# Routed experts: the upper half tile's weights moved by transfers on SyncE's queue in place of VectorE and ScalarE copies

### What is the reference?

```python
normed = layernorm(x) * ln_gamma + ln_beta
gates, top_i = softmax(top_k(softmax(normed @ router_w.T), 2))
for e in range(8):                                   # gate_up_w[e]: 1536 x 256, down_w[e]: 256 x 768
    gate, up = split(normed @ gate_up_w[e].T)
    out += comb[:, e] * ((silu(gate) * up) @ down_w[e].T)
out += swiglu(normed, shared_gate_up_w, shared_down_w)
```

### What does the change do?

The nine copies of a tile become nine transfers on SyncE's queue, SBUF to SBUF, 256 KB each (128 partitions of 2 KB), whose source is addressed by a register that SyncE loads. The semaphore of the gate/up copies is split in three, one for each part, and counts 16 a transfer. TensorE waits once for a part, ahead of the first product of its upper half, where it waited for each chunk. Two semaphores (`wide_bias`, `comb1`) go, and others serve in their place.

```diff
+            def upper_gate_up(i, off):
+                for j in range(PARTS):
+                    if not is_int(i, 0):
+                        after(sp, s.gu_done, PARTS * (i.n - 1) + j + 1)
+                    for k in range(KC):
+                        sp.dma_start(wt[j * KC + k][:, :], gu_part(off, k, j)).then_inc((s.wt_gu_0, s.wt_gu_1, s.wt_gu_2)[j], 16)
+
+            def upper_down(i, off):
+                after(sp, s.down_done, i.n)
+                for q in range(FC0 // 2):
+                    sp.dma_start(wt[PARTS * KC + q][:, :], dn_pair(off, q)).then_inc(s.wt_dn, 16)
+
+            after(sp, s.tile_off, 1)
+            after(sp, s.rows_stored, 16 * NB)
+            after(sp, s.sh_up_done, PIECES)
+            after(sp, s.experts_in, 16 * NE)
+            first = offset(sp, beat(0, 0), 1)
+            upper_gate_up(beat(0, 0), first)
+            upper_down(beat(0, 0), first)
             after(sp, s.x1s_ready, NB)
             sp.dma_start(wx, wx_d).then_inc(s.wx_in, 16)
...
+            def loads_and_store(i, nxt):
+
+                off = offset(sp, nxt, 1)
+                upper_gate_up(nxt, off)
+                store_result(i)
+                upper_down(nxt, off)
+
             with sp.Fori(0, STEPS // 2 - 1, 1) as j:
                 for k in range(2):
-                    store_result(beat(j, k))
-            for n in range(STEPS - 2, STEPS):
-                store_result(beat(0, n))
+                    loads_and_store(beat(j, k), beat(j, k + 1))
+            loads_and_store(beat(0, STEPS - 2), beat(0, STEPS - 1))
+            store_result(beat(0, STEPS - 1))
...
-            def upper_down(i):
-
-                off = offset(act, i, 1)
-                after(act, s.down_done, i.n)
-                for q in range(FC0 // 2):
-                    copy(wt[PARTS * KC + q][:, :], dn_pair(off, q)).then_inc(s.wt_dn, 1)
...
                 if not is_int(i, 0):
                     result(Beat(i.n - 1, 1 - i.half, i.pair - 1 + i.half))
-                    upper_down(i)
...
-            def upper_gate_up(off, j):
-
-                for k in range(KC):
-                    nc.vector.tensor_copy(wt[j * KC + k][:, :], gu_part(off, k, j)).then_inc(s.wt_gu, 1)
...
                     for k in range(KC):
                         mm(bank(j, rows=ROWS0), xgT[:, k * P:k * P + ROWS0], gu_part(off, k, j), start=k == 0, stop=k == KC - 1)
-                        after(pe, s.wt_gu, PARTS * KC * i.n + j * KC + k + 1)
+                        if k == 0:
+                            after(pe, (s.wt_gu_0, s.wt_gu_1, s.wt_gu_2)[j], 16 * KC * (i.n + 1))
                         last = mm(bank(j)[ROWS0:P], xgT[:, k * P + ROWS0:(k + 1) * P], wt[j * KC + k][:, :], start=k == 0, stop=k == KC - 1)
...
-                after(pe, s.wt_dn, FC0 // 2 * (i.n + 1))
+                after(pe, s.wt_dn, 16 * (FC0 // 2) * (i.n + 1))
```

More of the change, by code:

```diff
@@ L129 @@
 sh_up_done sh_silu sh_hid sh_down_done x1s_ready
-xg_even xg_odd xg_transposed xgT_ready wt_gu wt_dn gu_done silu_done h_ready h_transposed hT_first hT_second down_done y_copied y_even y_odd
-wx_in wide_bias w_transposed wn_ready m_done m_ready rows_of_bias
+xg_even xg_odd xg_transposed xgT_ready wt_gu_0 wt_gu_1 wt_gu_2 wt_dn gu_done silu_done h_ready h_transposed hT_first hT_second down_done y_copied y_even y_odd
+wx_in w_transposed wn_ready m_done m_ready rows_of_bias
 cx_0 cx_1 cx_2 cx_3
-comb1 x2_ready moments3 rstd3 xn3_ready xn3_transposed xn3T_ready
+x2_ready moments3 rstd3 xn3_ready xn3_transposed xn3T_ready
 cn_done cn_ready qk_done qkT_ready score_done score_max neg_max p_ready p_recip p_transposed pT_ready
@@ L708, in _ @@
             after(act, s.tile_off, 1)
-            after(act, s.experts_in, 16 * NE)
-            upper_down(beat(0, 0))
             run_tiles(act, tile)
@@ L1031, in next_rows @@
                 nc.vector.tensor_copy(xgT[:, :], bank(6, KC * P)).then_inc(s.xgT_ready, 1)
-            def upper_gate_up(off, j):
-                for k in range(KC):
-                    nc.vector.tensor_copy(wt[j * KC + k][:, :], gu_part(off, k, j)).then_inc(s.wt_gu, 1)
             def tile(i):
-                if not is_int(i, STEPS - 1):
-                    off = offset(dve, step_of(i, 1), 1)
                 for j in range(PARTS):
@@ L1043, in tile @@
                     tt(h_sb[:, j * C:(j + 1) * C], h_sb[:, j * C:(j + 1) * C], bank(j, C, at=C), ALU.mult).then_inc(s.h_ready, 1)
-                    if not is_int(i, STEPS - 1):
-                        upper_gate_up(off, j)
                 if not is_int(i, STEPS - 1):
@@ L1052, in _ @@
             after(dve, s.rows_stored, 16 * NB)
[L1053 to L1056, removed]
             next_rows(beat(0, 0))
@@ L1060, in _ @@
             after(dve, s.rows_in, 64)
-            nc.vector.tensor_copy(split(wide_b, KC), each(bx[:, :], TOK)).then_inc(s.wide_bias, 1)
+            nc.vector.tensor_copy(split(wide_b, KC), each(bx[:, :], TOK)).then_inc(s.x1s_ready, 1)
             run_tiles(dve, tile)
@@ L1067, in combine @@
                 after(dve, gathered(n), 32)
-                nc.vector.scalar_tensor_tensor(row(x_sb, n), y[:, 0:C], tb["g1"][:, n:n + 1], row(x_sb, n),
-                                               ALU.mult, ALU.add).then_inc(s.comb1, 1)
-                dve.wait_ge(s.comb1, n + 1)
+                then(nc.vector.scalar_tensor_tensor(row(x_sb, n), y[:, 0:C], tb["g1"][:, n:n + 1], row(x_sb, n), ALU.mult, ALU.add))
                 nc.vector.scalar_tensor_tensor(row(x_sb, n), y[:, C:2 * C], tb["g2"][:, n:n + 1], row(x_sb, n),
@@ L1435, in products_of_weights @@
                 after(pe, s.wx_in, 16)
-                after(pe, s.wide_bias, 1)
+                after(pe, s.x1s_ready, NB + 1)
                 for m in range(KC):
```

### What did one profiled run look like?

How to read it: one execution, slowest core, us unless ns; L and a number is a source line. 1 busy time by engine, 2 the same in 40 slices (tenths; PEclk the granted TensorE clock), 3 DMA queues, 4 the chain that set the end, 5 groups by cost and what they waited for, 6 DMA issues and landing times.

```text
span 436.4 us, 8069 instructions
## 1 busy us (share of the span) xinstructions
PE 401.7 (92%) x2678; PEld 322.1 (74%) x2679; DVE 213.8 (49%) x575; ACT 137.9 (32%) x348; POOL 125.6 (29%) x149
## 2 busy tenths in 40 slices
PE   8898999969989999999999997779999889999991
PEld 7686888858636677667776655647887679999990
DVE  2869778867854554444544441326763601121211
ACT  1122323121113333433334335134553222234320
POOL 0336565541310000100001000676231067311131
PEclk9989999998899999999999999969999999999997
DMA  7998691007420000100000000359962117764000
GB/s 240 371 419 351 251 332 35 10 21 281 174 88 22 24 19 24 36 28 24 21 24 33 12 14 29 109 186 328 385 273 66 39 42 238 263 220 181 16 15 15
DMA packets 17686, 57.38 MB, mean 131 GB/s; under 512 B 3856, under 2 KB 9827, under 8 KB 14586
## 3 DMA queue, kind: packets, MB, share of 16 engines
q1 hardware_dynamic: 12062, 48.45, 30.3%
q0 software_dynamic: 3584, 5.59, 4.6%
q10 hardware_dynamic: 2012, 2.97, 2.0%
HBM read 52.23 MB, written 6.60 MB: 135 GB/s over the span
## 4 chain that ended last, share of the span: by engine, by line
PE 67%; DVE 15%; POOL 7%; issue 5%; ACT 3%; DMA 1%; POOLq 0%; DVEq 0%; ACTq 0%
PE psum L1376 15%; PE psum L1566 8%; PE psum L1555 8%; PE psum L1389 5%; PE psum L1378 5%; PE psum L1388 5%; POOL wres L553 4%; DVE wres L795 3%; PE psum L1189 2%; DVE work L795 2%; POOL wres L484 2%; PE psum L1399 2%; DVE kq_s L798 2%; PE psum L1510 2%; DVE kq_m L798 2%
## 5 line engine op out<-in xcount | busy, mean ns | idle before, releaser
L1376 PE MATMUL psum<-wres,xgT 128*64 x192 | 85.7, 596 | 1.8 <-DVE xgT L1031 1.4
L1378 PE MATMUL psum<-wt,xgT 128*64 128x512 f32 x192 | 85.7, 596 | 0.0
L541 POOL DMA_INDIRECT xg<-rows_of_layer,index x16 | 17.6, 1098 | 120.5 <-PE psum L1189 105.7
L1376 PEld LDWEIGHTS psum<-wres,xgT 128*64 128x64 f32 x192 | 25.0, 137 | 34.0 <-issue 32.7
L1388 PE MATMUL psum<-wres,hT 128*64 x192 | 44.1, 379 | 2.2 <-ACT hT L601 2.2
L795 DVE TENSOR_TENSOR h_sb<-h_sb,psum 128x256 f32<-128x256 f32 x48 | 20.2, 421 | 51.1 <-ACT h_sb L699 51.1
L1389 PE MATMUL psum<-wt,hT 128*64 128x256 f32 x192 | 44.1, 379 | 0.0
L785 ACT ACTIVATE wres<-psum,b 128x150 f32<-128x150 f32 x64 | 24.7, 386 | 51.0 <-PE psum L1555 44.1
L1036 DVE COPY wt<-wres 128x512 f32 x96 | 36.1, 420 | 0.0
L699 ACT ACTIVATE h_sb<-psum 128x256 f32<-128x256 f32 x48 | 18.4, 383 | 55.9 <-PE psum L1378 55.9
L1555 PE MATMUL psum<-wres 128*128 128x150 f32 x256 | 34.0, 290 | 0.8 <-DVE wres L1149 0.8
(11 more groups left out here) (198 smaller groups left out, 714.3 us busy)
## 6 DMA issues: line engine op xcount, KB each, us to landing
wres<-in_experts SPq DMA_DIRECT2D x8, 2304.0 KB, 10.4
wres<-in_w SPq DMA_DIRECT2D x16, 1024.0 KB, 8.0
wres<-in_ctx SPq DMA_DIRECT2D x10, 361.0 KB, 5.3
results_by_slot<-y_sb SPq DMA_DIRECT2D x16, 128.0 KB, 1.7
wres<-in_ctx ACTq DMA_DIRECT2D x5, 361.0 KB, 11.4
rows_of_layer<-wres SPq DMA_DIRECT2D x8, 200.0 KB
rows_of_layer<-rows_sb SPq DMA_DIRECT2D x8, 100.0 KB
out<-wres SPq DMA_DIRECT2D x8, 100.0 KB
```

What stands on the lines that cost most here:

```text
L1376: mm(bank(j, rows=ROWS0), xgT[:, k * P:k * P + ROWS0], gu_part(off, k, j), start=k == 0, stop=k == KC - 1)
L1378: last = mm(bank(j)[ROWS0:P], xgT[:, k * P + ROWS0:(k + 1) * P], wt[j * KC + k][:, :], start=k == 0, stop=k == KC - 1)
```

### What were the times without the change?

| | |
|---|---|
| median of 3 runs (lowest to highest) | 439.51 us (436.8 to 442.85) |
| the profiled execution's own time | 438.32 us |
| its span | 436.4 us |
| TensorE matmul busy | 401.7 us (92%) |
| VectorE busy | 213.8 us (49%), of it 36.1 in the copies to `wt` |
| ScalarE busy | 137.9 us (32%), of it 26.5 in the copies to `wt` |
| mean granted clock of TensorE | 0.973 of 2.4 GHz |
| bytes moved by DMA | 57.38 MB, mean 131 GB/s |

### Did it help?

The kernel now needs 27.8% more time.

| | before | after |
|---|---|---|
| median (lowest to highest) | 438.26 us of 4 (436.8 to 442.85) | 559.59 us of 4 (558.44 to 564.68) |
| profiled execution, its span | 438.32, 436.4 us | 558.44, 556.5 us |
| TensorE busy | 401.7 us (92%) | 441.5 us (79%) |
| mean granted clock | 0.973 | 0.904 |
| bytes moved by DMA | 57.38 MB | 95.11 MB |

After over before is 1.2785, 95% interval 1.2729 to 1.2842: slower, as forecast, but 3.6 us above the top of the range and 41 us above the 519 us predicted.

What follows compares the result with a forecast made beforehand. The prediction took TensorE to bound the routed experts, with SyncE's order adding waits for gate/up loads behind the store. It summed 439.5 + 65 (landings) + 15 (slow clock) to about 519 us, range 492 to 556.

Steps and rivals of the forecast that it cites:

- The copies taken off VectorE and ScalarE give nothing: Routed experts: these copies lay beside TensorE's work, which bounds the stage, so taking them off gives about nothing.
- TensorE waits fourteen times, once in each of tiles 2 to 15: Routed experts: from tile 2 on, 14 tiles, TensorE must wait for a gate/up landing, idling some 3.5 to 4 us each.
- The first third of the gate/up weights (part 0) lands 5.0 to 5.7 us after the copy: Gate/up start: part 0 lands 5.0 to 5.7 us after y_copied, against 0.66; 4.3 to 5.0 us a tile, about 65 us.
- the step that let six issues and a register load run beside the data: SyncE's queue: six issues of 0.34 us and a register load overlap the data, adding some 0.3 us at the head.
- a stream of 1.4 MB: Ahead of part 0's landing: store, three down and two part 0 transfers, 3.4 to 4.1 us at 349 to 419 GB/s.
- The lower clock behind the waits costs 15 us, up to 35: Products behind TensorE's waits: if the clock falls in some waits, they run partly at 1.2 GHz; 15 us, up to 35.
- The case to the other side: Gate/up loads released when buffers come free: 5.6 to 6.8 us of 8.85, hidden, near 440 us; within 2% had 0.04.

### Why the direction was right and the size too small

**Main cause.** The changed kernel's loop on SyncE issues the gate/up transfers of tile n+2 only behind the store of tile n, which waits for a result that is copied out only 0.7 us before TensorE wants those weights. With the same nine transfers a tile issued one tile further ahead the kernel (the reordered kernel, below) took 443.2 us, 1.0% over before, where the change took 559.6. So 116 of the 121 us are the order, with the slow clock that follows from its waits, and not the transfers. In the trace of the change the first gate/up transfer starts each time 2.9 to 4.0 us behind the first down transfer, which follows the store, and never when its buffers come free. The Trainium skill states the rule behind it in "DMA: Bandwidth & Descriptors", section "Anatomy of one DMA — SWDGE (gpsimd) path", there for transfers that GpSimd issues: a semaphore wait happens on the issuing sequencer before dispatch, not in the DMA engines. The trace agrees for SyncE.

**The copies taken off VectorE and ScalarE give nothing.** Right. They lost 32 and 25 us of busy time, and TensorE's gate/up took 5.36 us a tile before and 5.36 in the reordered kernel, which has no copies either.

**TensorE waits fourteen times, once in each of tiles 2 to 15.** Right: fourteen, 77.7 us as the profile books them. One was missed: the last down's transfers stand behind a store too, and with no gate/up of a next tile to cover it TensorE waits 4.0 us; the last tile costs 3 us.

**The first third of the gate/up weights (part 0) lands 5.0 to 5.7 us after the copy.** This is the term that failed, in the step that let six issues and a register load run beside the data and put only some 0.3 us on them. The first upper product came 7.19 us after the copy in the mean. I had priced the wait as a stream of 1.4 MB with the issues hidden; SyncE's issues are the chain, in series ahead of the last landing. In one tile of the trace, where 7.7 us lie between the copy's end at 189.66 and the first upper product at 197.36: store 0.5, three down transfers 1.9, register load and loop turn 2.1, first gate/up 0.7, second from issue to landing 2.4. One price was taken from the wrong rows: 0.34 us an issue is the store's, while a 256 KB copy within SBUF costs 0.50 and 0.65 from one to the next; and the register load had no price of its own, where it took 0.5 to 1.1 us; in every second tile, behind the loop's turn, the first gate/up transfer came about 0.8 us later. With the bytes of each transfer halved and the transfers as many, the first upper product came 0.85 us earlier and the kernel took 554.4 us; a stream set by bytes was estimated at 530 to 538. Still, bytes are close behind: with the same bytes in four transfers for nine, a 512 KB transfer took 4.2 us to land for 2.4, and the kernel took 555.9 us in its one run, where a kernel bound by the issues was estimated at 540. The term came to 91 us, against about 65.

**The lower clock behind the waits costs 15 us, up to 35.** The mechanism was right, the size low: 25 us. In the waits of 5.0 to 6.0 us the granted clock fell to 0.50, 1.2 GHz, in every one of the fourteen tiles (gate/up 6.7 to 8.4 us in each), and stayed there for the first three to seven product pairs, 0.85 us apart for 0.43. I had let it fall in some of the waits only. With TensorE kept busy by products that nobody reads, gate/up was back from 7.17 to 5.36 us, the landing did not move, and the kernel took 539.0 us. Contention for memory, which would also slow products beside transfers, is thereby out. The Trainium skill's "TensorE: Matmul & The Clock Gate", section "HAM oscillation — how this bites in real kernels", describes a loop whose wait for a DMA in each step is long enough for the clock to fall, so that every step starts cold; the trace agrees, in fourteen steps of fourteen.

Sum: 91 + 25 + 3 = 119 us against 120.1 measured between the spans; predicted 65 + 15 = 80. Landing 26 short, clock 10 short, last tile 3 short.

**The case to the other side**, transfers in effect released when their buffers come free and hidden, near 440 us, was priced well: the reordered kernel took 443.2 us.

### What carries over to other kernels?

When waits and transfers share one issuing engine, write its program out in the order in which the waits end, tile by tile, and look for a load that is ready early behind a wait that ends late. Price such a queue by its own issue times, one after the other, with register loads and loop turns, and then by its bytes; cutting one alone returned 5 and 4 us here, and no run cut both. A wait of several us on TensorE in every step is to be priced twice, as idle time and as slow products behind it, and shortening it a little buys less than its length: two cuts of 0.85 and 0.89 us a tile, halved bytes and fewer transfers, each lost over half to slower products.

### What did the runs show of the hardware that I had not expected?

- Issuing a 256 KB transfer within SBUF from SyncE took 0.50 us, and 0.50 with half the bytes; the 128 KB store to DRAM took 0.35. The 512 KB one with two runs a partition took 0.64 (median).
- SyncE's load of a register took 0.81 us in the median behind three 256 KB transfers, 0.36 behind three of 128 KB, and 0.27 behind a single one of 768 KB (there 0.58 to 0.75 behind the loop's turn). That it grows with the transfers just issued is what these three numbers suggest; no run isolates it.
- In the 80 us shown of the reordered kernel 289 GB/s, 262 of them within SBUF, ran beside TensorE's products, VectorE and ScalarE without slowing the products: 5.36 us of gate/up in all tiles.
